# One program per engine in place of four blocks with barriers, and five hand-overs moved, in a layer of linear attention and feed-forward

### What is the reference?

```python
# layer 0; x: (16, 2048, 1024), 4 heads of 256
x = x + attn(_layernorm(x))      # bo, mem, z, betas are inputs
x = x + ffn(_layernorm(x))

# attn
q, k, v = split(h @ Wq.T), split(h @ Wk.T), split(h @ Wv.T)
aw = where(causal, einsum('bhqd,bhkd->bhqk', q, k), min)
attn = einsum('bhqk,bhkd->bhqd', softmax(aw), v)
sq = elu(q) + 1.0
A_mem = einsum('bhsd,hde->bhse', sq, mem) / (einsum('bhsd,hdo->bhso', sq, z) + 1e-06)
g = sigmoid(betas)
out = (g * A_mem + (1.0 - g) * attn) @ Wo.T + bo

# ffn, one of 8 groups of tokens with its own weights
h1 = einsum('gmh,goh->gmo', xg, W1) + b1
h2 = einsum('gmo,gho->gmh', h1, W2) + b2     # no nonlinearity between
```

### Which lines change?

The four blocks become one block in which each engine runs its four parts one behind the other. Each buffer or bank that two parts share gets a wait of its own. M's drain has eight staging tiles instead of two. Five hand-overs are moved: the fourth `a_mem` of a block from behind tile 8 to behind tile 9 (its copies and stores with it); the attention's broadcast of the reciprocals from before to behind the step's value product; the tail's mean and variance from the W stage to the Y stage before it (`mean_at`); the scaling and splitting from tile 4 to tile 0 of the next W stage (`norm_at`); the last block's layernorm into memory of its own (`ln_tile`).

```diff
-    st_m = [sem(f"st_m{i}") for i in range(2)]
+    st_m = [sem(f"st_m{i}") for i in range(8)]
-    mst = [sb(e1, f"mst{i}", 1024, BF16) for i in range(2)]
+    mst = [sb(e1, f"mst{i}", 1024, BF16) for i in range(8)]
...
@@ setup_scalar, setup_vector, store_m
-                    if g >= 2:
-                        e.wait_ge(st_m[g % 2], 16 * (g // 2))
-                    e.copy(mst[g % 2][:, 0:512], pb[it][:]).then_inc(act_m, 1)
+                    if g >= 8:
+                        e.wait_ge(st_m[it], 16)
+                    e.copy(mst[it][:, 0:512], pb[it][:]).then_inc(act_m, 1)
...
@@ setup_tensor (the bias product)
-        e.wait_ge(dve_m, 9)
+        e.wait_ge(dve_m, 13)
         for dc in range(NCH):
-            inst = e.matmul(pb[0][:, dc:dc + 1],
+            inst = e.matmul(pb[4][:, dc:dc + 1],
...
@@ setup, and likewise behind proj, attn
-    with nc.Block() as block:
-        block.sync(setup_sync)
-        block.scalar(setup_scalar)
-        block.vector(setup_vector)
-        block.tensor(setup_tensor)
-        block.gpsimd(setup_gpsimd)
@@ bank_free
-        if T >= 4:
+        if T < 4:
+            e.wait_ge(dve_m, 9 + T)
+        else:
@@ proj_vector, after the first subtract
+                if T == 0:
+                    e.wait_ge(st_wo, 16 * 8)
+                    for k in range(8):
+                        e.wait_ge(st_m[k], 32)
@@ proj_tensor
         def a_mem(a):
             e.wait_ge(dve_sql, 2 * a + 2)
+            if a == 0:
+                e.wait_ge(dve_be, 1)
+                e.wait_ge(dve_m, 15)
...
-                if i == 8:
+                if i == 9:
                     a_mem(4 * n + 3)
@@ proj_scalar (den_copy), proj_vector (am_out), proj_gpsimd (store_am)
-                if i in (8, 9):
-                    den_copy(4 * n + i - 6)
+                if i in (8, 10):
+                    den_copy(4 * n + i // 2 - 2)
@@ attn_sync
+        e.wait_ge(pe_qkv, 24 * NBLK)
@@ attn_scalar, before the first exponential
+                if g == 0:
+                    for i in range(4):
+                        e.wait_ge(st_qkv[i], 128 * NBLK)
+                        e.wait_ge(st_am[i], 16 * 16)
@@ attn_tensor
                 if g >= 3:
                     e.wait_ge(dve_mx, g - 2)
+                else:
+                    e.wait_ge(dve_lo, 24 * NBLK - 3 + g)
...
-            n = block_at(s - 25)
-            if n >= 0:
-                e.wait_ge(dve_rc, n + 1)
-                for a in range(4):
-                    inst = e.matmul(
-                        pb[6][:, a * 128:a * 128 + 128], ...
-                inst.then_inc(pe_rb, 1)
             g = s - LV
             if 0 <= g < NG:
...
+            n = block_at(s - 25)
+            if n >= 0:
+                e.wait_ge(dve_rc, n + 1)
+                for a in range(4):
+                    inst = e.matmul(
+                        pb[6][:, a * 128:a * 128 + 128], ...
+                inst.then_inc(pe_rb, 1)
@@ tail
-    def norm_at(kind, n, t):
-        m = -1
-        if kind == "W" and n >= 1:
-            m = n - 1
-        if kind == "Y" and n == NBLK - 2:
-            m = NBLK - 1
-        return m
+    def mean_at(kind, n):
+        if kind == "W":
+            return 0 if n == 1 else -1
+        return n + 1 if n + 1 < NBLK else -1
+
+    def norm_at(kind, n):
+        if kind == "W":
+            return n - 1
+        return NBLK - 1 if n == NBLK - 2 else -1
+
+    def ln_tile(n, hl, c):
+        o = hl * 4096 + c * 512
+        if n == NBLK - 1:
+            return ra[:, 16384 + o:16896 + o]
+        return ln2[:, o:o + 512]
@@ tail_sync
+        e.wait_ge(dve_pl, NG)
+        e.wait_ge(pool_sum, NG)
         load_xr(0)
@@ tail_scalar, tail_vector: t == 1 and the square root under mean_at, then
+                m = norm_at(kind, n)
+                if m >= 0 and t == (4 if m in (0, NBLK - 1) else 0):
...
-                        if m >= 1 and c == 0:
-                            e.wait_ge(pe_ff, 8 * m)
-                        e.copy(ln2[:, c * 512:c * 512 + 512],
-                               xc[:, c * 512:c * 512 + 512]
+                        if c == 0 and m >= 1:
+                            e.wait_ge(pe_ff, 8 * min(m, NBLK - 2))
+                        e.copy(ln_tile(m, 0, c), xc[:, c * 512:c * 512 + 512]
@@ tail_vector, before the first x1
+                    if k == 0:
+                        for i in range(2):
+                            e.wait_ge(st_mix[i], 32 * 16)
@@ tail_tensor
+                    if k == 3:
+                        e.wait_ge(dve_sub, NG)
...
+                    elif n == 0:
+                        e.wait_ge(dve_mx, NG)
...
-                if t == 0:
+                m = mean_at(kind, n)
+                if m >= 0 and t == 0:
                     e.wait_ge(pool_s, 8 * (m + 1))
...
-                if t == 3:
+                if m >= 0 and t == 3:
                     e.wait_ge(pool_ss, 8 * (m + 1))
@@ the only block
+    def on_tensor(e):
+        setup_tensor(e)
+        proj_tensor(e)
+        attn_tensor(e)
+        tail_tensor(e)
...
     with nc.Block() as block:
+        block.tensor(on_tensor)
```

More of the change, by code:

```diff
@@ L371, in setup_sync @@
         load_xt(e, 1)
-        for i in range(2):
-            e.wait_ge(st_m[i], 16 * 8)
-        e.wait_ge(st_wo, 16 * 8)
     def setup_scalar(e):
@@ L479, in setup_vector @@
                     e.wait_ge(act_m, g + 1)
-                    e.tensor_tensor(mst[g % 2][:, 512:1024], pb[it][:],
-                                    mst[g % 2][:, 0:512],
+                    e.tensor_tensor(mst[it][:, 512:1024], pb[it][:],
+                                    mst[it][:, 0:512],
                                     op=OP.subtract).then_inc(dve_m, 1)
         e.wait_ge(pe_be, 1)
-        e.tensor_tensor(beT[:], b2T[:], pb[0][:, 0:NCH],
+        e.tensor_tensor(beT[:], b2T[:], pb[4][:, 0:NCH],
                         op=OP.add).then_inc(dve_be, 1)
@@ L538, in store_m @@
             e.dma_start(out=m_s[:, :, it, osl * 512:osl * 512 + 512],
-                        in_=mst[g % 2][:].rearrange("p (a d) -> p a d", a=2)
-                        ).then_inc(st_m[g % 2], 16)
-    with nc.Block() as block:
-        block.sync(setup_sync)
-        block.scalar(setup_scalar)
-        block.vector(setup_vector)
-        block.tensor(setup_tensor)
-        block.gpsimd(setup_gpsimd)
+                        in_=mst[it][:].rearrange("p (a d) -> p a d", a=2)
+                        ).then_inc(st_m[it], 16)
     e1.close()
@@ L670, in proj_vector @@
                     am_out(4 * n + i // 2 - 2)
-                if i in (8, 9):
-                    am_out(4 * n + i - 6)
+                if i in (8, 10):
+                    am_out(4 * n + i // 2 - 2)
                 if i < 8:
@@ L758, in proj_tensor @@
                     w = i // 4
+                    if n == 0 and w == 0:
+                        e.wait_ge(dve_m, 16)
                     if w == 1 or n >= 1:
@@ L795, in proj_gpsimd @@
                     store_am(4 * n + i // 2 - 2)
[L796 to L804, removed]
+                if i in (8, 10):
+                    store_am(4 * n + i // 2 - 2)
     e2.close()
@@ L814, in _build_nc @@
     sring = sb(e3, "sring", RING * 512)
-    pring = sb(e3, "pring", PRING * 1024, BF16)
     mxr = [sb(e3, f"mxr{i}", 512) for i in range(2)]
     mcol = [sb(e3, f"mcol{i}", 4) for i in range(2)]
+    pring = sb(e3, "pring", PRING * 1024, BF16)
     psr = [sb(e3, f"psr{i}", 512) for i in range(2)]
@@ L1003, in attn_tensor @@
             if n >= 0:
+                if n == 0:
+                    e.wait_ge(act_den, 4 * NBLK)
                 e.wait_ge(dve_mx, LAST[n] + 1)
@@ L1038, in attn_tensor @@
                 n = BCAST.index(s)
+                if n == 0:
+                    e.wait_ge(dve_lo, 24 * NBLK)
                 e.wait_ge(dve_red, n + 1)
@@ L1047, in attn_tensor @@
                 inst.then_inc(pe_mb, 1)
-            n = block_at(s - 25)
-            if n >= 0:
-                e.wait_ge(dve_rc, n + 1)
-                for a in range(4):
-                    inst = e.matmul(
-                        pb[6][:, a * 128:a * 128 + 128],
-                        dcol[:, 4 + a:5 + a].broadcast_to([128, 128]),
-                        idnf[:], start=True, stop=True)
-                inst.then_inc(pe_rb, 1)
             g = s - LV
@@ L1066, in attn_tensor @@
                     e.wait_ge(act_pv, 2 * n)
+                elif i == 0:
+                    e.wait_ge(dve_am, 8 * NBLK)
                 for c in range(2):
@@ L1087, in attn_tensor @@
                     inst.then_inc(pe_den, 1)
+            n = block_at(s - 25)
[3 more added lines that the diff above has]
+                    inst = e.matmul(
+                        pb[6][:, a * 128:a * 128 + 128],
+                        dcol[:, 4 + a:5 + a].broadcast_to([128, 128]),
+                        idnf[:], start=True, stop=True)
+                inst.then_inc(pe_rb, 1)
     def attn_gpsimd(e):
```

(48 more changed lines are left out.)

### What does the profiler show before the change?

One profiled execution on the slowest core, in us unless ns is written; L12 is line 12 of the kernel. 1 busy time (PEld: TensorE's weight loads), 2 busy tenths in 40 slices (PEclk: granted clock), 3 DMA queues, 4 the chain that ended last, 5 costly groups with the idle time before them and its releaser, 6 DMA issues. The chain is left out here.

```text
span 3181.8 us, 44804 instructions; the slowest of 8 cores (3143.8 to 3181.8 us)
## 1 busy us (share of the span) xinstructions
PE 3013.8 (95%) x14421; PEld 1464.6 (46%) x14704; DVE 1706.9 (54%) x2540; ACT 1026.6 (32%) x1862; POOL 947.1 (30%) x992
## 2 busy tenths in 40 slices
PE   8989799999999999999899999999997999999997
PEld 3434344444444444444455555555553444444443
DVE  6647463645455463633378777777774332332342
ACT  4334222222212122211366665665663110100120
POOL 0000112121111212121156555665665322212230
PEclk9989899999999999999999999999998999999999
DMA  7766613131322313112423132322324312222101
GB/s 239 223 205 208 205 63 103 69 108 60 113 79 94 108 65 97 66 56 99 157 74 126 67 108 93 127 74 80 120 94 130 92 49 79 77 73 75 45 20 40
DMA packets 102646, 322.91 MB, mean 101 GB/s; under 512 B 14864, under 2 KB 16144, under 8 KB 96016
## 3 DMA queue, kind: packets, MB, share of 16 engines
q1 hardware_dynamic: 73360, 227.73, 22.8%
q0 software_dynamic: 29056, 92.30, 8.1%
HBM read 210.93 MB, written 109.05 MB: 101 GB/s over the span
## 5 line engine op out<-in xcount | busy, mean ns | idle before, releaser
L753 PE MATMUL pb<-ln,ra 128*128 128x512 bf16 x2508 | 638.3, 380 | 20.8 <-PEq L542 18.1
L1102 POOL TENSOR_TENSOR psr<-psr,sring 128x512 f32<-128x512 f32 (+3 forms) x288 | 338.2, 1174 | 257.9 <-ACT sring L934 252.8
L753 PEld LDWEIGHTS pb<-ln,ra 128*128 128x128 bf16 x2560 | 251.1, 98 | 330.0 <-issue 40.5
L677 DVE TENSOR_TENSOR qst<-pb,qst 128x512 bf16<-128x512 f32 x192 | 132.7, 691 | 494.3 <-ACT qst L627 340.0
L506 PE MATMUL pb<-w2hl,w1hl 128*128 128x512 bf16 x1505 | 337.4, 385 | 28.2 <-DVE w2hl L428 26.6
L1303 PE MATMUL pb<-ln,rb 128*128 128x512 bf16 x1506 | 335.0, 382 | 7.7 <-DVE ln L1255 6.2
L753 PE MATMUL pb<-rb,ln 128*128 128x512 bf16 x1505 | 331.0, 379 | 1.6
L627 ACT CAST qst<-pb 128x512 bf16<-128x512 f32 x192 | 112.4, 585 | 681.5 <-PE pb L753 673.4
L784 POOL DMA_DIRECT2D qk_s<-qst x128 | 88.0, 688 | 689.1 <-DVE qst L677 689.1
L997 DVE TENSOR_TENSOR pring<-sring,pring 128x512 bf16<-128x512 f32 (+1 forms) x320 | 265.9, 831 | 7.3 <-ACT sring L934 7.2
L983 DVE TENSOR_TENSOR mxr<-pb,mxr 128x512 f32<-128x512 f32 (+3 forms) x288 | 172.0, 597 | 157.6 <-ACT sring L925 154.5
(11 more groups left out here) (118 smaller groups left out, 3827.9 us busy)
## 6 DMA issues: line engine op xcount, KB each, us to landing
w1f<-w SPq DMA_DIRECT2D x64, 512.0 KB, 4.3
qk_s<-qst POOLq DMA_DIRECT2D x128, 256.0 KB, 2.5
w2f<-w2t SPq DMA_DIRECT2D x64, 256.0 KB, 4.6
xnat<-x SPq DMA_DIRECT2D x32, 512.0 KB, 4.5
xT<-xt SPq DMA_DIRECT2D x64, 256.0 KB, 7.9
am_s<-amb POOLq DMA_DIRECT2D x64, 256.0 KB, 3.4
v_s<-qst POOLq DMA_DIRECT2D x128, 128.0 KB, 2.4
ra<-qk_s SPq DMA_DIRECT2D x16, 1024.0 KB, 11.8
```

The costliest lines, as they stand in the source:

```text
L677: e.tensor_tensor(qst[T % 4][:, 512:1024], pb[T % 4][:], qst[T % 4][:, 0:512], op=OP.subtract).then_inc(dve_lo, 1)
L753: inst = e.matmul(pb[T % 4][:], st_, mv_, start=(c == 0 and p == 0), stop=(c == NCH - 1 and p == 2))
L1102: e.tensor_tensor(ps[:, c0:512], ps[:, c0:512], sl(g, c0), op=OP.add).then_inc(pool_sum, 1)
```

### How fast was the old version?

| | us |
|---|---|
| median of 3 runs (lowest, highest) | 3154.76 (3152.39, 3159.09) |
| profiled execution: its own time, its span | 3183.55, 3181.8 |
| span of the cores: 0 to 3, 4 to 7 (medians) | 3178.6, 3151.8 |
| granted TensorE clock of the cores 0 to 3, 4 to 7 (medians) | 0.968, 0.978 |
| busy in the span: PE, DVE, ACT, POOL | 3013.8 (95%), 1706.9 (54%), 1026.6 (32%), 947.1 (30%) |
| one tile of M drained at the end of the setup: cast on ACT (L413), subtract on DVE (L480) | 0.58, 0.69 |

### What was expected?

TensorE, busy for 95% of the span, sets the end. Waits of 68 us plus about 10 for the clock make 78 off 3155, or 3077; with a little for new waits 3081 us, between 3062 and 3105.

### What happened to the run time?

The kernel now needs 1.6% less time.

The changed kernel takes 0.9835 times the time of the kernel before (95% interval 0.9818 to 0.9852): about 3103 us against 3155, 52 us less. The median of its four timed runs, 3161.32 us, is no measure of it: in two of them the cores of one die had a granted clock of only 0.88 to 0.96, as happened in runs of the kernel before too, and the other two took 3100.94 and 3105.08 us. The prediction was 3081 us.

The account below looks back on a forecast made before the run.

Parts of the forecast that it names:

- That the change can win only where TensorE stands still or runs slowly: Whole kernel: TensorE is busy for 95% of the span, so only its waits and slow stretches can be won.
- The barriers: Three barriers cost TensorE 18.1, 7.3 and 7.3 us; 15.5 us of the first and all of the others go: 30 us.
- a part of 10 us for the clock: Clock returning late after gaps: about 10 us saved at two barriers, the last layernorm and partly behind memory reads.
- The fourth memory read: Projection: each block's fourth read waits 2.4 us, 19.2 in all; another tile of 24 matmuls ahead removes all 19.
- The broadcast of the reciprocals: Attention: it waits 16.1 us in 11 blocks; the value product put ahead saves 10, some waiting moving to the next hand-over.
- the last layernorm: Tail: the last block's layernorm wait of 6.2 us goes.
- the variance: Tail: the variance product's 25.0 us of waits mostly stay, since GpSimd's chain of eight sums still decides; 3 us saved.
- The way to the other side: Whole kernel: denser work is granted a lower clock; 0.03 less costs about 80 us, giving about 3162; slower given chance 0.02.
- the 4 us taken off for new waits: Whole kernel: a little of the saving taken off for new waits, from 3077 us to the predicted 3081.

### Why was the prediction right in direction and 22 us too low?

The change made the kernel faster by 52 us (ratio 0.9835, interval 0.9818 to 0.9852); the forecast was 74 us, 3081 us against about 3103. What made it faster is that TensorE no longer stands still at the barriers (with the eight staging tiles worth 42 us) and before one memory read (28 us), and runs less at the lower clock behind such gaps. What the forecast had wrong is one of the five moves, that of the broadcast of the reciprocals: it made the kernel slower, by 26 us in the attention, where 10 us were to be saved.

1. **That the change can win only where TensorE stands still or runs slowly: right.** In the projection after the change TensorE is busy for 1119.80 of 1119.80 us at a granted clock of 1.00, and the part is 35 us shorter.

2. **The barriers, forecast at 30 us of waits (15.5 of the 18.1 at the first, and all of 7.3 and 7.3) and a part of 10 us for the clock: right, but low.** With all five hand-overs as in the kernel before, and only the barriers and the drain's two staging tiles replaced, the kernel took 3112.45 us against 3154.31, 42 us less (ratio 0.9859, interval 0.9826 to 0.9892): by the medians 20 us before the projection, 8 in it and 14 in the attention. Of these 14 the barrier is 7.3; much of the rest is the clock, since TensorE was busy in the attention for 827.88 and 835.74 us before (cores 7 and 5) and for 824.41 us for the same products with the barriers gone (core 5). In the setup two things went that no run tells apart, the barrier and the shortage of staging tiles: TensorE's waits for the split W2 there fell too, from 22 to 30 us down to 18 to 23 by core. The bias product waits for its fifth drained tile 2.5 to 4.4 us by core in the changed kernel, against 0 to 4.2 before.

3. **The fourth memory read, forecast at 19 us and a part of the 10 for the clock: right, low on the clock.** Put back alone behind tile 8, the kernel took 3129.28 us against 3100.94, 28 us more: 19.4 us of waits, and on core 5 another 6.0 us for the same matmuls.

4. **The broadcast of the reciprocals, forecast to save 10 us: wrong, and the step that failed.** Putting it back alone took the kernel from 3100.94 to 3078.97 us and the attention from 880 to 884 us down to 856 to 859: the move costs 26 us of attention, or 22 us by the lowest times of the kernel. The forecast read one row, TensorE's 16.1 us of waits for VectorE's reciprocals, and took 10 of them as TensorE's to save; that something would move on to the next hand-over was in it only as a discount on this row. It left out who waits for the broadcast. VectorE multiplies by it as the first work of its next step; with the broadcast 1.3 us later VectorE stood 42.7 us before that multiply instead of 5.2, with the subtract and the maximum behind it, and TensorE waited for the maximum (14.1 us instead of 6.3) and for ScalarE's copy (18.6 us, before not at all). The delay travels. Here is one block after the change, core 5 (start, length, what), followed from its reciprocals to the value product that opens the next block, four score tiles on:

```profile
1722.31 0.23 DVE L955 TENSOR_SCALAR dcol<-dcol,gt 128x4 f32<-128x4 f32 x1 [0.18 <-DVE dcol L951]
1724.30 1.05 PE L1092 MATMUL pb<-idnf,dcol 128*128 128x128 f32 x8
1725.53 1.28 DVE L964 TENSOR_TENSOR mixf<-mixf,pb 128x512 f32<-128x512 f32 x2 [1.61 <-PE pb L1092]
1729.47 2.95 POOL L1119 TENSOR_TENSOR mixf<-mixf,amr 128x512 f32<-128x512 f32 x2
1732.56 0.62 ACT L943 CAST mixhl<-mixf 128x512 bf16<-128x512 f32 x1 [1.06 <-POOL mixf L1119]
1734.61 1.06 ACT L914 COPY mixf<-pb 128x512 f32<-128x512 f32 x2
1735.82 1.46 PE L1070 MATMUL pb<-pring,ra 128*128 128x512 bf16 x6 [2.40 <-ACT mixf L914]
```

And the same block with the broadcast put back alone, core 2:

```profile
1719.17 0.23 DVE L955 TENSOR_SCALAR dcol<-dcol,gt 128x4 f32<-128x4 f32 x1 [0.18 <-DVE dcol L951]
1719.86 1.05 PE L1059 MATMUL pb<-idnf,dcol 128*128 128x128 f32 x8
1721.09 1.29 DVE L964 TENSOR_TENSOR mixf<-mixf,pb 128x512 f32<-128x512 f32 x2 [0.32 <-PE pb L1059]
1725.04 2.96 POOL L1119 TENSOR_TENSOR mixf<-mixf,amr 128x512 f32<-128x512 f32 x2
1728.14 0.62 ACT L943 CAST mixhl<-mixf 128x512 bf16<-128x512 f32 x1 [1.06 <-POOL mixf L1119]
1730.19 1.06 ACT L914 COPY mixf<-pb 128x512 f32<-128x512 f32 x2
1732.00 1.13 PE L1059 MATMUL pb<-idnf,dcol 128*128 128x128 f32 x8 [1.72 <-DVE dcol L955]
1732.96 1.46 PE L1079 MATMUL pb<-pring,ra 128*128 128x512 bf16 x6
```

Counted from the start of the reciprocals' scaling (1722.31 and 1719.17), the multiply starts after 3.22 us against 1.92, GpSimd's addition after 7.16 against 5.87, ScalarE's last cast after 10.25 against 8.97 and its copy of the next block's sums after 12.30 against 11.02: the same 1.3 us at each station, and the last one is what TensorE waits for, 2.40 us. With the broadcast in front TensorE waits there too, 1.72 us for the reciprocals, but ScalarE's copy ends at 1731.25 (1730.19 and 1.06), only 0.75 us before the broadcast starts. By these times TensorE would have waited about 1 us for the copy with the value product in front, so most of the 1.72 us was not there to be saved.

The Trainium skill says of the executing queues, in "Perfetto Trace Analysis", section "Tensor Engine Instruction (MATMUL, LD_WEIGHTS)": "ACT/DVE/GPSIMD are strict FIFO". The runs agree: with the multiply moved behind the subtract and the maximum of its step, and the broadcast left late, the kernel took 3063.30 us, and the wait for the copy fell from 18.6 to 4.7 us.

5. **How the 26 us split.** Part of them are waits and part are slower matmuls. Here is the attention on core 6, first of the changed kernel, then of the one with the broadcast put back alone (length, busy PE, PEld, DVE, ACT, POOL, granted clock, DMA):

```profile
1487.60:2368.10 880.50, 833.97 (x4865) 475.94 (x4864) 668.57 (x1119) 529.89 (x1087) 521.99 (x446) 0.98 0.29 101
1512.70:2368.40 855.70, 825.30 (x4866) 472.00 (x4865) 668.69 (x1119) 530.69 (x1087) 522.77 (x446) 0.99 0.32 104
```

TensorE's waits in these windows add up to 45.3 and 30.4 us, so 15 of the 25 us on this core are waiting, and 9 are the same products taking longer. Over the eight cores it is 13 to 16 us of waits and 5 to 13 of slower matmuls. In the first 800 us of the attention the granted clock fell four to six times on each core of the changed kernel, and with the broadcast back on none (no window of 10 us below 0.95). One of the falls, core 6, behind one of the waits for ScalarE's copy:

```profile
1624.67 1.70 PE L1070 MATMUL pb<-pring,rb 128*128 128x512 bf16 x6 [2.40 <-ACT mixf L914]
...
1625.00:1630.00 5.00, 5.00 (x24) 3.35 (x22) 4.63 (x7) 1.63 (x4) 4.00 (x4) 0.66 1.05 421
```

By VectorE's order the 26 us split in another way. With VectorE's multiply behind the subtract and the maximum of its step the broadcast's place is worth 10 to 11 us (attention of 834 to 835 against 844 to 846 us), with the multiply first 26 (856 to 859 against 880 to 884). About 15 us thus go through VectorE's order. Of the other 10, core 5 shows 6 as waits of TensorE (16.5 us with the broadcast late, 10.1 with it ahead) and 2 as slower matmuls (824.78 against 822.97 us busy); why these waits stay was not taken apart. That the cause is not the missing barrier or the new place of the buffers is shown by the same move in the kernel before: alone it made that one slower, ratio 1.0091 (1.0027 to 1.0155).

6. **The tail, forecast at 6.2 us for the last layernorm, 3 for the variance and a part of the clock: right in the sum.** The tail is 9 us shorter. The layernorm's wait is gone; the variance product still waits 22.8 us of 25.0, and with all five moves undone 23.3, so its move saved 0.5 us: three tiles still lie between it and the mean, and what it waits for is GpSimd's chain of sums.

7. **The way to the other side, a lower clock for denser work: did not come in the runs compared.** In the profiled execution all eight cores of the changed kernel had 0.984 to 0.986, those of the kernel before 0.967 to 0.979.

By runs and parts the account is 42 (barriers and staging tiles) + 28 (memory read) + 9 (tail) - 26 (broadcast) = 53 us; measured 52. The first three make 79 us, where the forecast had 68, 58 of waits and 10 for the clock: what lies beyond the waits was about twice what was put down. The broadcast was missed by 36 us, from 10 saved to 26 lost. The 11 us too few elsewhere and the 4 us taken off for new waits hid part of that miss, so that about 3103 us lies 2 us inside the stated range of 3062 to 3105 is in part luck. With the broadcast left alone the forecast's own sum, 78 less 10, would have been 3087 us; the kernel with the broadcast back took 3079.

### What carries over to other kernels?

A wait of the busiest engine for another engine's result is not its own to save: before an instruction is moved later to hide the wait, look up who waits for that instruction, and what stands behind the waiting one in its engine's order. Here 15 us of visible waits were removed, 30 us of others came in their place, some matmuls ran at a lower clock, and the stage grew by 26 us, through an engine that was itself busy for 76% of the stage; moving one multiply behind two unrelated instructions was worth 22 to 38 us. The three barriers between the parts cost the 33 us that the rows show and, with the staging tiles, some 10 us more, the clock among them, and each can be replaced by a wait on the buffer that is really shared.

### What did the runs show of the hardware?

Gaps of the same length did not all cost the same. With the memory read put back, TensorE stood still eight times for 2.4 to 2.7 us (core 5). Behind three of the eight the granted clock fell, to 0.83 in each of the windows from 715 to 725, 859 to 869 and 1146 to 1156 us; in windows laid likewise about the other five it stayed at 1.00. Two memory reads of that core, the first behind no wait, the second behind one of the three:

```profile
850.77 2.75 PE L724 MATMUL pb<-sqhl,memhl 128*128 128x512 bf16 x12
...
861.94 4.29 PE L724 MATMUL pb<-sqhl,memhl 128*128 128x512 bf16 x12 [2.38 <-DVE sqhl L641]
```

The same twelve matmuls took 4.29 instead of 2.75 us, in the five microseconds in which the granted clock was 0.67. What tells the three from the five was not tried. The attention of the changed kernel shows the same: 0.66 in the five microseconds behind a wait of 2.40 us on core 6, while on core 5 the wait of 2.40 us at 1735.82 us was followed by no fall.
